# Routing steps of the second feed-forward spread over the attention loop, engine by engine

## The diff under test

One function that gave 4 yields per step from step 114 on to all three engines is replaced by a table for each engine: triples (first step, last step, yields per step). VectorE's statistics, softmax, top 2 and ranks (yields 1 to 34 of its generator) come behind steps 72 to 97, and its slots, one-hot matrices and expert table (yields 35 to 62) behind steps 116 to 122; the last yields, with the read of the inverse permutation, behind step 126. ScalarE has the exponential of the gate behind step 84, the first `xn` behind step 99, one per step behind 100 to 113 and two per step behind 114 to 122. TensorE has the counts behind step 115 and all 32 inverse matmuls behind step 124. What is computed stays the same.

```diff
-        def in_attention(i):
-            return 4 * int(i >= PAIRS * (BATCH - 2) + 2)
+        def spans(*parts):
+
+            return lambda i: sum(ticks for first, last, ticks in parts if first <= i <= last)
...
             side = route_scalar(act, 2)
-            attention_scalar(act, side, in_attention)
+            attention_scalar(act, side, spans((84, 84, 17), (99, 99, 22), (100, 113, 1), (114, 122, 2)))
...
             side = route_tensor(pe, 2)
-            attention_tensor(pe, side, in_attention)
+            attention_tensor(pe, side, spans((115, 115, 39), (124, 124, 35)))
...
-                             (side, in_attention, PAIRS * (BATCH + 1) - 1))
+                             (side, spans((72, 82, 1), (86, 86, 12), (87, 97, 1), (116, 116, 13), (117, 119, 3),
+                                          (120, 122, 2), (126, 126, 18)), PAIRS * (BATCH + 1) - 1))
```

## What the kernel has to compute

```python
def ffn(x):                       # 8 experts, hidden 352, top 2
    scores = softmax(x @ gate_w.T)
    _, sel = top_k(scores + expert_bias, 2)
    order = argsort(sel.reshape(-1), stable=True)
    routed = x[order // 2] * top_scores_sorted[:, None]
    h = silu(routed @ w1[e]) * (routed @ w3[e])       # per expert e
    return zeros.at[order // 2].add(h @ w2[e])
x = x + 0.5 * ffn(layernorm(x))
x = x + attention(layernorm(x))   # 16 heads of 8, 256 x 256 softmax per head and batch
x = x + 0.5 * ffn(layernorm(x))
```

## Baseline

| what | value |
|---|---|
| time, median of 3 (lowest, highest) | 844.92 us (841.66, 845.21) |
| the profiled execution: its own time, its span | 848.85 us, 847.0 us |
| busy: PE, DVE, ACT, POOL | 77%, 52%, 47%, 36% of the span |
| granted TensorE clock, mean | 0.886 |
| chain that ended last: PE, DVE, ACT, issue | 52%, 17%, 9%, 8% |
| `xn` (L482), 128 times | 54.6 us, 485 ns each |
| maxima (L917), 256 times | 162.7 us, 683 ns each |

### One profiled run, no edit

The page is one execution under the profiler, slowest core; times in us unless marked ns, Lnnn a source line. Parts: engine busy times, 40 slices in busy tenths (PEclk is TensorE's granted clock), DMA queues, the critical chain, the costliest instruction groups (busy, mean ns, idle before and its releaser), DMA issues.

```text
span 847.0 us, 14693 instructions
## 1 busy us (share of the span) xinstructions
PE 650.3 (77%) x4966; PEld 482.8 (57%) x4966; DVE 437.1 (52%) x1115; ACT 394.8 (47%) x926; POOL 302.0 (36%) x311
## 2 busy tenths in 40 slices
PE   4237989999987469887988998676798989789500
PEld 4236878888873124444545554335597879679500
DVE  3724572222345578977988888672457122123211
ACT  0332673433431147766767777584257334324200
POOL 5026453556412443034000000102654245654474
PEclk9999999999995579989989999875899889999855
DMA  6153796778835344234433433015379567667422
GB/s 228 38 182 101 205 265 175 218 204 230 224 114 175 97 125 137 90 119 147 132 95 98 136 120 91 2 50 168 76 223 262 169 169 224 191 177 215 138 77 62
DMA packets 114746, 126.01 MB, mean 149 GB/s; under 512 B 12464, under 2 KB 96944, under 8 KB 114416
## 3 DMA queue, kind: packets, MB, share of 16 engines
q1 hardware_dynamic: 88688, 98.05, 38.4%
q0 software_dynamic: 9088, 18.63, 8.9%
q10 hardware_dynamic: 16896, 8.39, 3.3%
HBM read 89.37 MB, written 35.39 MB: 147 GB/s over the span
## 4 chain that ended last, share of the span: by engine, by line
PE 52%; DVE 17%; ACT 9%; issue 8%; POOL 5%; DMA 4%; another core or an unknown queue 4%; SPq 1%; ACTq 1%; POOLq 0%; DVEq 0%
PE banks L624 10%; PE banks L602 7%; PE banks L607 7%; PE banks L612 7%; PE banks L823 5%; DVE mx L917 5%; POOL rows L541 3%; ACT xn L482 3%; ACT PT L837 3%; PE banks L592 2%; PE banks L796 2%; PE banks L753 2%; PE banks L442 2%; ACT oT L890 2%
## 5 line engine op out<-in xcount | busy, mean ns | idle before, releaser
L521 POOL DMA_INDIRECT xe<-routed_rows,idx x156 | 151.1, 969 | 212.4 <-DMA routed_rows<-xn 77.7
L917 DVE TENSOR_REDUCE mx<-banks 128x2 f32<-128x512 f32 x256 | 162.7, 683 | 25.3 <-PE banks L798 19.2
L541 POOL DMA_INDIRECT rows<-slots_out,slot x128 | 123.4, 964 | 106.0 <-ACT PT L837 32.3
L837 ACT ACTIVATE PT<-banks 128x512 f32<-128x512 f32 x256 | 140.3, 603 | 42.6 <-PE banks L809 33.5
L675 DVE TENSOR_TENSOR hidT<-banks,act 96x256 f32<-96x256 f32 (+1 forms) x92 | 35.0, 380 | 235.3 <-ACT act L657 176.3
L624 PE MATMUL banks<-WR,hidT 128*128 128x128 f32 x936 | 121.1, 277 | 7.2 <-ACT ye L665 5.6
L624 PEld LDWEIGHTS banks<-WR,hidT 128*128 128x128 f32 x936 | 113.1, 193 | 10.8 <-issue 8.6
L602 PE MATMUL banks<-xeT,WR 128*128 128x256 f32 (+1 forms) x368 | 91.4, 372 | 19.6 <-issue 19.1
L492 POOL TENSOR_TENSOR rough<-var,half_power 128x16 f32<-128x16 f32 (+1 forms) x8 | 18.4, 2294 | 218.2 <-DVE var L258 218.2
L607 PE MATMUL banks<-xeT,WR 128*96 128x256 f32 (+1 forms) x368 | 88.6, 366 | 6.3 <-DVE hidT L675 6.3
L612 PE MATMUL banks<-xeT,WR 128*128 128x256 f32 (+1 forms) x368 | 88.2, 364 | 0.0
(11 more groups left out here) (155 smaller groups left out, 852.6 us busy)
## 6 DMA issues: line engine op xcount, KB each, us to landing
WR<-in_experts SPq DMA_DIRECT2D x92, 544.0 KB
stacks<-split SPq DMA_DIRECT2D x32, 384.0 KB
slots_out<-ye SPq DMA_DIRECT2D x156, 64.0 KB
routed_rows<-xn ACTq DMA_DIRECT2D x32, 256.0 KB
QS<-stacks SPq DMA_DIRECT2D x64, 112.0 KB
KS<-stacks SPq DMA_DIRECT2D x64, 112.0 KB
xe<-routed_rows,idx POOLq DMA_INDIRECT x156
rows<-in_xt SPq DMA_DIRECT2D x2, 1024.0 KB, 9.3
```

What stands on the lines that cost most here:

```text
L521: eng.indirect_dma_start(xe[:, i % XR, a, :], None, routed_rows[h], bass.IndirectOffsetOnAxis(ap=idx[h][:, tile:tile + 1], axis=0))\
L541: eng.indirect_dma_start(rows[:, k, t, :], None, slots_out[h], bass.IndirectOffsetOnAxis(ap=slot[h][:, k, t:t + 1], axis=0))\
L837: eng.activation(PT[:, u % 4, 1 - k].rearrange("p t n -> p (t n)"), PS[f % 3], ACT.Exp, scale=scale).then_inc(s_exp2, 1)
L917: eng.tensor_reduce(mx[:, :, e, pair], MAXIMA[f % 3][:, :].rearrange("p (q n) -> p q n", q=2), AX.X, ALU.max).then_inc(s_max, 1)
```

## Timing with the edit

New time over old: 1.0041, so close to no change.

| | before | after |
|---|---|---|
| time, median of 26 | 846.23 us (841.59 to 850.76) | 849.61 us (844.32 to 854.30) |
| ratio, 95% interval | | 1.0041 [1.0021, 1.0060] |
| the profiled execution: time, span | 848.85, 847.0 us | 850.79, 849.0 us |
| granted TensorE clock, mean | 0.886 | 0.890 |
| busy DVE, ACT | 52%, 47% | 51%, 47% |

The change made the kernel 0.4% slower, near 3.5 us. I had forecast 836 us, 10 us less.

A forecast was written before the change was run, and what follows sets the result against it. The prediction took VectorE as nearly full in the loop and the tail as routing in series. Loop cost 12 us, tail gain 15 and experts gain 6 summed to -9 us: 836 us, range 826 to 847.

The forecast's parts named there:

- forecast 15: Tail behind the last maxima: estimated 41 us in place of 55.7, so 15 us gained.
- The loop loses 12 us: Attention loop, batches 9 to 14: the moved routing costs 12 us in all, on VectorE and ScalarE.
- VectorE's share, put at 9: Attention loop, steps 72 to 97: about 14.6 us moved onto VectorE against near 6 us idle, 9 us of loss.
- ScalarE's, put at 3: Attention loop, steps 99 to 113: 15 xn operations, about 9 us against 6 us of room, 3 us more.
- The work moved on VectorE, put at 14.6 us: Into steps 72 to 97: 3.19 us of statistics, some 4 of small operations and a 7.5 us piece.
- In the tail all of the routing stands in series with little else: Tail, from first statistics at 534.81 us to first transpose of the experts at 590.53: 55.7 us, routing in series.
- Nine steps with two exponentials and two xn each take 25 us: First part of the new tail: nine such steps take about 25 us of the estimated 41.
- Then five steps of exponentials, 7 us, and 9 us of output chain: Rest of the new tail: five exponential steps, 7 us, and some 9 us of the last batch's output chain.
- The experts gain 6 us: Experts: gathers and weights wait for nothing, TensorE enters with less idle behind it, 6 us gained.
- The way to the other side that I named: Loop batches 9 to 11: starved TensorE's clock falls, 25 us lost, about 851 us; slower by over 0.5% given 0.15.

The follow-up runs named there:

- a second trace: The changed kernel itself run again, beside the kernel before on one chip: 855.91 us, ratio 1.0061 [1.0027, 1.0095].

## Looking back

### Why the prediction was wrong

The main cause: the attention loop paid for the moved work, and the tail behind it, from the last maxima to the first transpose of the experts, hardly shrank. The loop grew by 9.6 us (8.4 in a second trace), the tail fell by 1.8 us (0.9 in the second) where I had forecast 15, and the experts gave 4.0 us back. Net: the ratio of 1.0041.

Why the tail hardly shrank: two paths run in it side by side, the routing and the attention's own steps, which TensorE and ScalarE hand to each other (values, exponentials, output). In the kernel before, the chain of waits that ended last held 28.6 us of the routing's pieces among the tail's 55.8 us: statistics, inverse square root and counts, xn with their stores, the first gather. Some of them:

```profile
534.89 3.11 DVE stats L244 x16
539.58 2.90 POOL rough L492
576.34 0.79 ACT xn L482 x2
577.57 1.66 ACT xn L482 x4
587.77 2.52 DMA xe<-routed_rows,idx
```

In the changed kernel 8.9 us of routing are left on that chain, but the attention's own pieces and gaps on it grew from some 27 to some 45 us. They had run beside the routing before. With all routing left out the tail still took 36.4 us, so all of it together had cost 19.5 us before, and that was the most that moving it could win. The attention's path of the changed kernel is longer than these 36.4 us: TensorE's own share of it ran mostly at a granted clock of 0.50 (with all routing left out at 1.00 for the first 26 us), so that the sixteen matmuls of the values took 1.93 us and not 1.07, and TensorE had the inverse matmuls in one piece of 4.66 us to do.

The change took 13.1 us of VectorE's busy time and 6.1 of ScalarE's out of the tail. In the loop, where VectorE has 2 us free in a batch of 15.3, they brought the 8.4 to 9.6 us.

Point by point:

- "The loop loses 12 us." Right in kind, somewhat high: 8.4 to 9.6 us. VectorE's share, put at 9, was 7.1 in the first trace (3.79 + 0.74 + 2.57 by batch) and 5.9 in the second, ScalarE's, put at 3, was 2.5. The work moved on VectorE, put at 14.6 us in large part from the start and end times of its pieces, was 11.8 us of busy time in its new place.
- "In the tail all of the routing stands in series with little else." Wrong, and the first step to fail: about half of the chain was routing, and the attention's path beside it was nearly as long. In the middle third of the tail, from 20 to 41 us behind the last maxima, VectorE and ScalarE lost 13 and 10 us of work, TensorE got 5.2 us more, and the stretch went from 20.9 to 21.5 us.
- "Nine steps with two exponentials and two xn each take 25 us." Fair, though the rows named for it give less (18 xn at 2.5 us for four are 11 us, and an exponential stands in none of them): the eight steps behind the last maxima took 21.4 us, but they had taken 20.6 before, so this part of the tail gave nothing back. With most of the last xn left out they took 18.6 us, 2.8 less for 4.7 us of ScalarE's work, so ScalarE is not alone in setting them.
- "Then five steps of exponentials, 7 us, and 9 us of output chain." This is the term that was mis-sized: 32.7 us in place of 16. Three things were left out, about 17 us together. First, a step is a chain of values, transposes and exponentials; the same 13 steps take 22 us without any routing, 6 us more than counted. Second, the 32 inverse matmuls are TensorE's own work, 4.66 us in one piece there, and no term of the sum had them. Cut into four pieces they gave a tail of 50.3 us, 3.8 less than the change, and the whole kernel was then faster than before (0.9939 [0.9902, 0.9976]); with 31 of them left out and one kept the tail was no shorter, 50.6 us. So the one piece cost some 4 us, and what its work alone costs is not separated from its place. Third, a rest of about 7 us: the middle third took 18.6 us with one inverse matmul against 11.3 without routing, with TensorE busy 13.9 us at a granted clock of 0.59 against 8.5 at 1.00. That this rest is the clock's is argued and not shown; a few waits differ too.
- "The experts gain 6 us." 4.0: the first gather came at 576.8 us in place of 586.5, and the first transpose of the experts no longer waited for it.
- The way to the other side that I named, VectorE starving TensorE until its clock falls in the loop, was not shown: the clock was 0.91 in one batch of the first trace, with TensorE busy for 15.89 of 19.14 us, and 1.00 in the next two, with 14.14 of 16.03 and 14.34 of 17.86. The loss came from a tail that didn't shrink.

What stays open: what makes the clock fall in the tail, and what it costs there. With six more matmuls behind each step it was 0.98 for the first 19 us (0.77 to 0.86 without, in four runs) and that third was 2 us shorter; then it fell with TensorE busy for 2.9 to 4.0 of every 4 us, and the kernel was 1.4% slower than before. With the clock of the middle third at 0.72 in place of 0.50, in the kernel without most of the last xn, that third was as long as in the first trace of the change. No run held the clock at 1.00 through the tail with the routing in place.

### What to carry to other kernels

What a stretch costs without the work in question is the number to have before moving the work: the busy time of what is moved says what the other place will pay, and the most that the old place can give is the stretch's length less that floor. The chain that ended last names the work on it and not the second path beside it. Here the nearly full loop paid 8.4 to 9.6 us for some 12 us of VectorE's work and 6 us of ScalarE's, and the tail gave back 0.9 to 1.8 us. When work is placed engine by engine, look at how the piece lies on the engine that carries the chain: cutting 4.7 us of inverse matmuls into four pieces gave 3.8 us of the tail, more than all the work that was moved out of it, and turned a loss of 0.4% into a gain of 0.6%.

### What the runs showed of the hardware

- With six matmuls added behind each step of the tail, the granted clock of TensorE stood at 1.00 in a stretch of 4 us with TensorE busy for 3.64, at 0.83 in the next with 2.86, and fell to 0.50 in the third, with TensorE busy for all 4.00; in the run without routing it stood at 1.00 with TensorE busy for 8.47 us of 11.33. Its busy share alone did not tell which level it got.
- The inverse matmuls (bf16, 128 weights wide, 78 columns) took 4.87 us for 32 in the changed kernel at a granted clock of 0.50, and 4.84 us in the kernel without most of the last xn at 0.85, by the same view: their time did not follow the clock. The sixteen matmuls of the values took 1.93 us at 0.50 and 1.07 at 1.00.
- With 31 of the 32 inverse matmuls left out, so that by the code the gathers fetch mostly one row, the phase of the experts took 13.7 us longer (266.2 against 252.5 us). The queue of the gathers took 12.7% of the DMA engines' time in place of 8.8% for the same 9088 packets, and TensorE waited 8.2 us for weights where it had not.
